# Where the prologue of a vision tower kernel issues its weights, splits its first pixels and folds its class query

### What is the reference?

```python
pe = conv(pixel_values, conv_w, stride=14)                  # 588 pixels -> 256 channels, 12x12 patches
red, win = grid.mean over 3x3, the 9 patches of each window
q  = ln(red, la_ln_q) @ la_wq
k, v = ln(win, la_ln_kv) @ la_wkv
local_out = red + softmax(q * scale, k) v @ la_proj_w + la_proj_b
gq = ln(class_emb, ga_ln_q) @ ga_wq                         # the same for all images
gk, gv = ln(local_out, ga_ln_kv) @ ga_wkv
cls_out = class_emb + softmax(gq * scale, gk) gv @ ga_proj_w + ga_proj_b
patch_out = local_out @ mod_w + mod_b
```

### What does the change do?

SyncE issues most weights behind the pixels of group 0, in two sets (`class_in`, `late_in`); ScalarE issues the set `fold_in` ahead of its first rounding. VectorE makes `x_lo` of group 0 and of two blocks of group 1, and GpSimd only the block (1, 2), after the first `red_hat`. The folds are laid between the units on TensorE. The norm of the class query moves behind the first `red_hat`, its two products into `body(0)`.

```diff
@@ SyncE
             for j in range(NB):
                 load(0, j)
+            weight(gwkv, "ga_wkv", class_in)
+            row("ga_ln_kv_g", class_in)
+            weight(router, "w_router", class_in)
+            weight(wq, "la_wq", late_in)
+            weight(gwq, "ga_wq", late_in)
+            for t, n in ((proj, "la_proj_w"), (mod_w, "mod_w"), (gproj, "ga_proj_w")):
+                weight(t, n, late_in)
+            for n in KEPT_ROWS:
+                row(n, late_in)
@@ GpSimd
-            for g, j in ((0, 0), (0, 1), (0, 2), (1, 0), (1, 1), (1, 2)):
-                split_lo(g, j)
+            pool.wait_ge(dve_front, RED_HAT)
+            split_lo(1, 2)
@@ ScalarE
-            split_hi(0, 0)
-            for t, n in ((wkv, "la_wkv"), (wq, "la_wq"), (gwkv, "ga_wkv"), (gwq, "ga_wq"), (proj, "la_proj_w"),
-                         (gproj, "ga_proj_w"), (mod_w, "mod_w"), (router, "w_router")):
-                act.dma_start(...).then_inc(weights_in, 16)
...
+            act.dma_start(col_vectors[:, :, :], a["cols"]).then_inc(fold_in, 16)
+            act.dma_start(wkv[:, :, :], mpn(a["la_wkv"])).then_inc(fold_in, 16)
+            act.dma_start(rows["la_ln_kv_g"][:, :], ...).then_inc(fold_in, 16)
+            for j in range(NB):
                 split_hi(0, j)
@@ TensorE, body(..., first=False)
                     if nxt and k == 1:
                         turn_window_sums(g + 1, 1 - slot)
+                        if first:
+                            class_query()
...
                     query_keys(g + 1)
+                if first:
+                    class_query_keys()
@@ TensorE, prologue (after)
+            conv_part(0, 0, 15)
+            pe.wait_ge(fold_in, 48)
+            turn_keys(0, wkv)
+            value_bias(0, wkv, "la_ln_kv_b")
...          # mean of class_emb
+            conv_part(0, 15, 15)
+            pe.wait_ge(class_in, 48)
+            turn_keys(1, gwkv)
+            value_bias(1, gwkv, "ga_ln_kv_b")
...          # mean of router
+            pe.wait_ge(pre_v, WV_SCALED)
+            value_means(0, wv_fold)
+            conv_part(0, 30, 30)
+            pe.wait_ge(pre_v, GWV_SCALED)
+            value_means(1, gwv_fold)
+            conv_part(0, 60, 24)
             pe.wait_ge(pre_v, SQ_DONE)
...          # mean of squares of class_emb
+            conv_part(0, 84, 6)
             turn_window_sums(0, 0)
             turn_red_hat(0)
+            pe.wait_ge(late_in, 16 * (5 + len(KEPT_ROWS)))
             queries(0)
             conv_part(1, 0, AHEAD)
             query_keys(0)
-            body(0, 0, tail=False)
+            body(0, 0, tail=False, first=True)
@@ VectorE, prologue (after)
+            split_lo(0, 0)
+            dve.wait_ge(fold_in, 48)
+            scale_values(wkv, wv_fold, "la_ln_kv_g")
+            split_lo(0, 1)
+            split_lo(0, 2)
+            dve.wait_ge(class_in, 48)
+            scale_values(gwkv, gwv_fold, "ga_ln_kv_g")
+            fold_keys(0, wk_fold, "la_ln_kv_g")
+            center_values(0, wv_fold)
+            for i in range(2):
+                window_sums(0, 0, i)
+            split_lo(1, 0)
+            fold_keys(1, gwk_fold, "ga_ln_kv_g")
...          # biases, masks, router, class_emb less its mean, squared
+            center_values(1, gwv_fold)
+            for i in (2, 3):
                 window_sums(0, 0, i)
+            split_lo(1, 1)
...
             for i in range(4, 2 * NB):
                 window_sums(0, 0, i)
-            front(0)
+            front(0, class_norm)          # class_norm runs between red_hat and the qk copies
             body(0, 0, tail=False)
+            class_query_keys()
```

More of the change, by code:

```diff
@@ L136, in tower @@
         lo_part = sb("lo_part", [P, 2, P])
+        gwkv = sb("gwkv", [P, 2, 2 * C])
+        gwq = sb("gwq", [P, 2, C])
+        gwk_fold = sb("gwk_fold", [P, 2, C])
+        gq_block = sb("gq_block", [P, 2, HEADS])
+        rows["ga_ln_kv_g"] = sb("row_ga_ln_kv_g", [P, C])
         with ExitStack() as stack:
@@ L140, in tower @@
             wkv = sb("wkv", [P, 2, 2 * C])
[L141 to L146, removed]
+            rows["la_ln_kv_g"] = sb("row_la_ln_kv_g", [P, C])
         stack = phase1
@@ L198, in tower @@
         conv_w_in = sem("conv_w_in")
-        weights_in = sem("weights_in")
+        fold_in, class_in, late_in = sem("fold_in"), sem("class_in"), sem("late_in")
         w_split = sem("w_split")
@@ L259, in tower @@
         W_SPLIT = 4
-        SQ_DONE = 4 + 2 * 5 + 2 + 5 + 3
-        QHAT_DONE = SQ_DONE + 1 + NR + 3
+        WV_SCALED, GWV_SCALED = 2, 4
+        SQ_DONE = GWV_SCALED + 5 + 2 + 5 + 4 + 3
+        QHAT_DONE = SQ_DONE + 1 + 1 + NR + 3
         GQ_DONE = QHAT_DONE + HEADS
@@ L265, in tower @@
         MASKS = 8 + 8 + 2 + E
-        W_DMAS = 8 + len(KEPT_ROWS) + len(SETUP_ROWS) + 1
         LOTS = (range(0, 4), range(4, 12), range(12, NT))
@@ L309, in rows_back, with weight, row @@
                 sp.dma_start(h_rows[0:n, t, :], scratch[t * R:t * R + n, :]).then_inc(h_in[lot_of(t)], 16)
+            def weight(t, n, done):
+                sp.dma_start(t[:, :, 0:a[n].shape[1]], a[n].rearrange("(m p) n -> p m n", p=P)).then_inc(done, 16)
+            def row(n, done):
+                sp.dma_start(rows[n][:, :], a[n].rearrange("(o c) -> o c", o=1).broadcast_to([P, C])).then_inc(done, 16)
             for j in range(NB):
                 load(0, j)
+            weight(gwkv, "ga_wkv", class_in)
[7 more added lines that the diff above has]
+                row(n, late_in)
             sp.dma_start(scratch_img[:, 0:TOK:TOK - 1, :], a["cls_tok"].broadcast_to([IMGS, 2, C]))\
@@ L507, in body @@
                 if nxt:
-                    conv_move(g + 1, 1 - slot, 0)
-                    conv_move(g + 1, 1 - slot, 1)
+                    for n in range(2):
+                        conv_move(g + 1, 1 - slot, n)
                     if split:
@@ L546, in body @@
                     front_keys(g + 1)
-            split_hi(0, 0)
-            for t, n in ((wkv, "la_wkv"), (wq, "la_wq"), (gwkv, "ga_wkv"), (gwq, "ga_wq"), (proj, "la_proj_w"),
-                         (gproj, "ga_proj_w"), (mod_w, "mod_w"), (router, "w_router")):
[L552 to L557, removed]
+            act.dma_start(col_vectors[:, :, :], a["cols"]).then_inc(fold_in, 16)
+            act.dma_start(wkv[:, :, :], mpn(a["la_wkv"])).then_inc(fold_in, 16)
+            act.dma_start(rows["la_ln_kv_g"][:, :],
+                          a["la_ln_kv_g"].rearrange("(o c) -> o c", o=1).broadcast_to([P, C])).then_inc(fold_in, 16)
+            for j in range(NB):
                 split_hi(0, j)
@@ L752, in local_out, with body @@
                 last.then_inc(pe_tail, 1)
-            def body(g, slot, tail=True, nxt=True, ahead=True):
+            def body(g, slot, tail=True, nxt=True, ahead=True, first=False):
                 at = AHEAD
@@ L797, in body @@
                 pe.transpose(ps[0:TT, 7, 0:TH], soft[0:TH, :, :], ident[0:TH, 0:TH]).then_inc(pe_main, 1)
-                conv(2 * NB * NPR - AHEAD - CONV_D - CONV_C - NTT)
+                conv(2 * NB * NPR - at)
                 assert not nxt or at == 2 * NB * NPR, at
@@ L840, in body, with class_query, class_query_keys, turn_keys @@
                     query_keys(g + 1)
+                if first:
+                    class_query_keys()
                 if tail:
                     pe.wait_ge(dve_tail, g * DT)
[L845 to L850, removed]
+            def class_query():
+                pe.wait_ge(pre_v, QHAT_DONE)
+                for hc in range(2):
+                    for m in range(2):
+                        last = pe.matmul(ps[:, 7, 2 + hc:3 + hc], gwq[:, m, P * hc:P * hc + P], small[:, 8 + m:9 + m],
+                                         start=(m == 0), stop=(m == 1))
+                last.then_inc(pre, 1)
+            def class_query_keys():
+                pe.wait_ge(pre_v, GQ_DONE)
+                for m in range(2):
+                    for hc in range(2):
+                        last = pe.matmul(ps[:, 7, 8 + 8 * m:16 + 8 * m], gwk_fold[:, hc, P * m:P * m + P],
+                                         gq_block[:, hc, :], start=(hc == 0), stop=(hc == 1))
+                last.then_inc(pre, 1)
+                pe.wait_ge(pre_v, SETUP_V)
+            def turn_keys(b, w):
                 for hc in range(2):
@@ L855, in _, with value_means @@
                 last.then_inc(pre, 1)
-            pe.wait_ge(pre_v, 4)
-            for b, w in enumerate((wv_fold, gwv_fold)):
+            def value_means(b, w):
                 for m in range(2):
@@ L861, in _, with value_bias @@
                 last.then_inc(pre, 1)
-            for i, (w, bc) in enumerate(((wkv, "la_ln_kv_b"), (gwkv, "ga_ln_kv_b"))):
+            def value_bias(i, w, bc):
                 for hc in range(2):
@@ L867, in _ @@
                                          cols[bc][:, m:m + 1], start=(m == 0), stop=(m == 1))
-            for m in range(2):
```

(95 more changed lines are left out.)

### What does the profiler show before the change?

How to read it: one execution, slowest core, us unless ns; L and a number is a source line. 1 busy time by engine, 2 the same in 40 slices (tenths; PEclk the granted TensorE clock), 3 DMA queues, 4 the chain that set the end, 5 groups by cost and what they waited for, 6 DMA issues and landing times.

```text
span 807.4 us, 15659 instructions
## 1 busy us (share of the span) xinstructions
PE 709.8 (88%) x5401; PEld 665.8 (82%) x5401; DVE 489.6 (61%) x1582; ACT 371.6 (46%) x778; POOL 248.4 (31%) x164
## 2 busy tenths in 40 slices
PE   2475999999999999999999999999955658659998
PEld 2375999999999999999999999999854547548877
DVE  3653758667576576765767657666644177873146
ACT  1312454555545545455455554554411046685343
POOL 4622242534425344253443533433000032170000
PEclk9686999999999999999999999999967568869999
DMA  9611021422314223142130431400004090000012
GB/s 312 199 46 44 23 71 45 144 62 80 100 42 142 72 70 103 38 142 84 58 115 28 140 95 47 127 22 1 8 0 131 12 311 4 1 0 1 1 33 86
DMA packets 45674, 61.39 MB, mean 76 GB/s; under 512 B 2936, under 2 KB 43080, under 8 KB 45640
## 3 DMA queue, kind: packets, MB, share of 16 engines
q1 hardware_dynamic: 41975, 57.29, 22.8%
q10 hardware_dynamic: 3664, 3.65, 1.4%
HBM read 56.34 MB, written 4.85 MB: 76 GB/s over the span
## 4 chain that ended last, share of the span: by engine, by line
PE 82%; DVE 11%; DMA 2%; ACT 2%; ACTq 1%; issue 1%; SPq 0%; DVEq 0%
PE ps L677 31%; PE ps L805 9%; PE ps L782 8%; PE ps L774 4%; PE ps L1024 4%; PE ps L716 3%; PE ps L703 2%; PE ps L740 2%; PE ps L729 2%; PE ps L1067 2%; PE ps L924 2%; PE ps L1036 2%; PE ps L751 2%; DVE newton L1085 1%; PE ps L958 1%
## 5 line engine op out<-in xcount | busy, mean ns | idle before, releaser
L398 POOL TENSOR_TENSOR x_lo<-x_raw,x_hi 128x1512 fp32r<-128x1512 f32 (+1 forms) x48 | 167.3, 3485 | 333.8 <-DVE gs_all L1244 135.2
L677 PE MATMUL ps<-x_hi,w_hi 128*128 128x378 f32 (+3 forms) x480 | 171.2, 357 | 14.8 <-DVE w_lo L1114 14.8
L677 PE MATMUL ps<-x_hi,w_lo 128*128 128x378 f32 (+3 forms) x480 | 167.6, 349 | 0.0
L677 PE MATMUL ps<-x_lo,w_hi 128*128 128x378 f32 (+3 forms) x480 | 166.6, 347 | 0.0
L677 PEld LDWEIGHTS ps<-x_hi,w_hi 128*128 128x128 f32 (+1 forms) x480 | 92.6, 193 | 15.2 <-DVE w_lo L1114 14.8
L1283 DVE BATCH_NORM_STATS2 stats<-tok 126x6 f32<-126x256 f32 x160 | 63.2, 420 | 50.6 <-ACT tok L503 50.5
L677 PEld LDWEIGHTS ps<-x_lo,w_hi 128*128 128x128 f32 (+1 forms) x480 | 92.6, 193 | 0.9
L677 PEld LDWEIGHTS ps<-x_hi,w_lo 128*128 128x128 f32 (+1 forms) x480 | 92.5, 193 | 0.9
L470 ACT ACTIVATE pe_t<-ps 128x378 f32<-128x378 f32 (+1 forms) x96 | 46.7, 488 | 101.2 <-PE ps L677 101.2
L782 PE MATMUL ps<-qk,pe_t 128*126 128x112 f32 x640 | 82.4, 271 | 0.0
L805 PE MATMUL ps<-spread,tok 126*128 126x112 f32 (+1 forms) x640 | 80.3, 282 | 1.7 <-DVE spread L1337 1.7
(11 more groups left out here) (265 smaller groups left out, 1213.7 us busy)
## 6 DMA issues: line engine op xcount, KB each, us to landing
x_raw<-in_x SPq DMA_DIRECT2D x32, 756.0 KB, 4.5
x_raw<-in_x SPq DMA_DIRECT2D x16, 792.0 KB, 4.7
x_raw<-in_x SPq DMA_DIRECT2D x32, 118.1 KB, 4.4
h_rows<-tower_rows SPq DMA_DIRECT2D x18, 126.0 KB
out_rows<-y_rows SPq DMA_DIRECT2D x18, 126.0 KB
tower_rows<-patch SPq DMA_DIRECT2D x17, 128.0 KB, 1.7
w_proj<-in_w_proj SPq DMA_DIRECT2D x1, 2048.0 KB, 16.6
x_raw<-in_x SPq DMA_DIRECT2D x16, 123.8 KB, 4.9
```

The lines of the kernel that those rows point to most:

```text
L398: pool.tensor_tensor(x_lo[:, 0:KFULL, c:c + n], x_raw[:, 0:KFULL, c:c + n], x_hi[:, 0:KFULL, c:c + n].bitcast(F32), ALU.subtract)
L677: mm = pe.matmul(ps[:, m, 0:w], wt[0:kk, k, P * m:P * m + P], xt[0:kk, k, c:c + w], start=(i == 0), stop=(i == NPR - 1))
```

### How fast was the old version?

| | before |
|---|---|
| median of three runs | 809.34 us |
| the profiled execution's own time | 809.17 us |
| its span | 807.4 us |
| busy over the span: PE / DVE / ACT / POOL | 88% / 61% / 46% / 31% |
| PE busy in 10-20, 20-30, 30-40 us | 5.24, 4.08, 4.59 us |
| PE busy in 40-50, 50-60, 60-70, 70-80 us | 10.00, 5.71, 4.13, 7.68 us |
| granted clock in the seven stretches from 10 us on | 1.00, 0.76, 0.55, 0.83, 0.80, 0.50, 0.68 |
| granted clock in 80-90, 90-100, 100-110 us | 1.00 in each |
| DMA share in 0-10, 10-20, 20-30 us | 0.83, 1.06, 0.75 |
| GB/s in 0-10, 10-20, 20-30 us | 262, 361, 223 |

### Did it help?

The edit saved 2.7% of the run time.

The changed kernel took 788.63 us (median of four runs, 787.11 to 789.67) against 809.38 us (median of four runs too), a ratio of 0.9734 with a 95% interval of 0.9702 to 0.9767. That is 20.8 us less by the medians and 21.5 us by the ratio; the kernel before has one run of 812.63 us. Its profiled execution took 789.67 us over a span of 787.9 us.

What follows compares the result with a forecast made beforehand. TensorE's idling ahead of the first body, for `w_lo` and scaled value weights, was taken as the bound. The turn at about 40 instead of 65.2 us gains 25, less 2 for class work: 23 to 24, giving 786 us, range 779 to 793.

Steps and rivals of the forecast that it cites:

- VectorE stalls beside GpSimd: Ahead of the first body: VectorE stalls while GpSimd works; with GpSimd silent, `w_lo` takes about 2 us instead of 5.6.
- The start of the units: Convolution on TensorE ahead of body 0: units start near 13 us, with about 3 us going to the slow clock.
- The transpose of the window sums ("the turn") at about 40 us: Ahead of body 0: units end near 38 us, VectorE's waits push the turn to about 40, against 65.2: 25 us gained.
- some waits in it: Unnamed waits in VectorE's 20 us list of splits, folds and sums, pushing the turn from 38 to about 40 us.
- From the turn to body 0, 14.8 us with the norm of the class query hidden: Stretch before body 0: 14.8 us as before; class norm takes up to 8 us on VectorE, costing 0 to 1 us.
- The class products in body 0, 1 to 2 us: Body 0: the two class query products and the wait for `mod_w` add 1 to 2 us; later bodies unchanged.
- The strongest rival: Prologue: fold set lands near 26 us on saturated DMA queues, VectorE's list becomes the chain, 812 us; slower given 0.02.

### Why was the prediction right, and the one term that was too small?

**The main cause.** The first body, the attention of the first group of images, starts 24.0 us earlier, at 55.99 instead of 80.02 us, because TensorE is without a product for 22.1 us ahead of it instead of 38.6; the bodies from the second on run at their old pace. Three parts of the change were undone one at a time. With the early `x_lo` subtractions (the remainders of the split pixels) back on GpSimd the kernel took 797.4 us; with all weights issued by ScalarE and awaited together, 798.1 us; with the class query worked out ahead of the transpose of the first window sums, 793.7 us; the changed kernel took 788.6 us and the kernel before about 809.5 us. The losses, 9.8, 10.2 and 5.3 us by the ratios, add up to 25 us where the change won 21.5 by its ratio, so the parts depend a little on each other. The fourth part, the folds of the weights laid between the convolution's matmuls ("units") on TensorE, was not undone alone, and what it is worth is not shown.

**VectorE stalls beside GpSimd: right for what the change moved, but said too broadly.** The prediction said that VectorE stands still while GpSimd subtracts, and that `w_lo` would take about 2 us instead of 5.6. It took 1.56 us, an `x_lo` block took 1.80 + 0.56 us, and the first unit started at 13.2 us (13 foreseen). With the subtractions back on GpSimd `w_lo` took 13.19 us. The prediction read the stall from two scalings of 128x256 weights (`wv_fold`) that took 8.34 us beside GpSimd, and took as its witness a 128x512 operation of 0.68 us on the quiet engine. That operation reads one input from PSUM, and such a one is not slowed: in the run with the subtractions on GpSimd it took its usual 0.69 us beside one of them. The fair witness in the trace of before is the same scaling on the other weights, just after GpSimd fell silent (start, duration):

```profile
34.75 0.60 DVE L1120 TENSOR_SCALAR gwv_fold<-gwkv,col_vectors 128x256 f32<-128x256 f32 x2
```

It took 0.60 us, where the two scalings beside GpSimd had taken 8.34 us.

The Trainium skill, in "SBUF — State Buffer", section "Who interferes with whom", says that a VectorE instruction with two SBUF inputs contends with a GpSimd instruction that reads SBUF, while one with at most one SBUF input, outside the two-port modes, does not. The traces agree with both: the 0.69 us above are a VectorE subtraction of means in PSUM from `wv_fold`, and in the changed kernel the product of a 128x1 column in SBUF with itself took 3.00 us instead of 0.16 beside GpSimd's one block. The scaling of 128x256 elements reads one tensor and one column, and it stalled too; no run shows in which mode it ran.

**The start of the units.** The prediction gave about 3 us to a slow clock there. The first 15 products did take 0.33 us each instead of 0.18, which is 2.3 us, but the granted clock reads 1.00 in that stretch (13.18 to 18.26 us), so that it was the clock is not shown.

**The transpose of the window sums ("the turn") at about 40 us: right in time, half right in its cause.** It came at 40.85 us, and the units ended near 38 us, as foreseen. The prediction put the remaining 2 us on VectorE's own list of splits, folds and sums and on "some waits in it", and named none. The one that bound the turn was for pixels: VectorE idled 2.95 us for a block of group 1, which SyncE issued behind eleven weights and rows. With the eight that were needed last behind those pixels the turn came at 37.95 us, body 0 at 51.80 us, and the kernel took 784.9 us.

**From the turn to body 0, 14.8 us with the norm of the class query hidden: right.** It took 15.1 us. The norm, with GpSimd's one split beside it, lasted from 45.56 to 52.08 us, and VectorE then idled 2.48 us before the `qk` copies.

**The class products in body 0, 1 to 2 us: the step that was mis-sized.** Of the 24.0 us the kernel kept 20.1 behind body 0, so this cost 3.9 us. The prediction had 1 to 2 us for the two products and the wait behind them. The two products are 0.79 and 1.00 us, of which about 0.4 us fill an idle spot that was there before. Then comes a wait of 0.95 us for VectorE's copy into `mod_w` and its sum of rows. Behind it the granted clock fell to 0.50 of 2.4 GHz (its 1.2 GHz level) for some 3 us: from 90.28 us to the first units in body 1 (the attention of the second group) it took 3.99 us where it took 2.40 before, so 1.6 us more. The prediction had nothing for the clock. With the second product ahead of the products that make `qk` of the next group, so that the wait vanishes, only 1.1 us were given back. This term explains most of the miss of about 3 us: 786 us forecast, 788.6 measured, inside the range of 779 to 793.

**The strongest rival did not come about, and was priced too high.** It had the first set of weights land near 26 us and the kernel at 812 us. The set had landed by 12.95 us. With all weights late the kernel still took 798.1 us, since VectorE went through its list from 26.2 us on without GpSimd beside it and without the class query, which ahead of the turn costs 9.3 us: the turn came at 49.5 us, not behind the 65.2 us of before.

**Open.** Why the clock fell behind a gap of 0.95 us in the changed kernel and not behind one of 0.79 us in the run with the late set behind the pixels is not settled. Neither the length of the gap nor its place in the program decides it alone: in the runs with the subtractions on GpSimd and with the weights as before the gap was 0.79 us at the same place, and the clock fell to 0.50.

### What carries over to other kernels?

Before work is given to a second engine, look at what the first one's operations last while the second runs: here GpSimd's "free" subtractions stretched 1.6 us of VectorE's work to 5.6 and 13.2 us, and VectorE did the same work in half the time. Count transfers on a semaphore by who needs them first, and order the issuing queue by need across kinds: weights that nobody needed until 47 us stood ahead of pixels that VectorE idled for. And where work is hidden in a full TensorE stage, put its result's wait behind other products, since a gap of 0.95 us cost 2.5 us here with the slow clock behind it.

### What did the runs show of the hardware?

- With ScalarE free of weight issues GpSimd's subtractions follow one another at once, and VectorE gets slower: `w_lo` took 5.58 us before the change and 13.19 us in the changed kernel with the subtractions back on GpSimd.
- The stall is the same for a tiny operation: 3.00 us for a product of 128x1 elements that takes 0.16 us alone.
- A gap of 0.95 us in TensorE's work was followed by about 3 us at 0.50 of the full clock in the changed kernel; gaps of 0.79 us were followed by it in two runs and not in a third, and without a gap the clock stayed at 1.00 in spite of products one and eight columns wide.
- The pixels issued at 17.64 us took 11.50 us to land, although the queues were not full all that time (257 GB/s in the mean, and under 150 GB/s from 20.6 to 23.9 us); with the late set behind them they were issued from 13.18 us on and rounded from 22.90 us on, so they took at most 9.7 us from the first issue, which in the changed kernel was at 17.00 us.
